# Three fp32r products, GpSimd rows and a longer look-ahead in the first stage of a four-stage kernel

### What is the reference?

```python
def _L0_gnn_ref(x, adj, weight, bias):
    y = jnp.einsum('nm,bmd->bnd', adj, x)
    return jnp.einsum('bnd,do->bno', y, weight) + bias

x = x + _L0_gnn_ref(_layernorm(x), adj, L0_gnn_weight, L0_gnn_bias)
x = x + _L0_ffn_ref(_layernorm(x), L0_ffn_weight)   # fp8 rounding with a scale from the largest |value| of all
x = x + _L1_gnn_ref(_layernorm(x), adj, L1_gnn_Wq, L1_gnn_Wk, L1_gnn_Wv)
x = x + _L1_ffn_ref(_layernorm(x), L1_ffn_W, L1_ffn_b)
```

### Which lines change?

The second product is split: y and the weight each become an fp32r high part and an fp32r low part (high by ScalarE, low by a subtraction on VectorE), and the product is the sum of three fp32r products instead of one fp32 product. The first-norm rows move from VectorE to GpSimd, and are made four units ahead instead of three; VectorE writes the negated mean (`centre`) and the reciprocal for them. Of the second-norm rows ScalarE writes two tiles of four, GpSimd the other two. The negative mean of the second norm moves from VectorE to ScalarE, with two buffers. The bias is added in two halves. The transfers of x stand before those of the attention and MLP weights. The last five units stand outside the loop instead of three.

```diff
@@ -151,6 +151,8 @@
         squares = sb("squares", [P, UT])
         nmean = sb("nmean", [P, UT])
         shift = sb("shift", [P, 4, UT])
+        centre = shift[:, 0]
+        nmean_a = [nmean, sb("nmean_odd", [P, UT])]
         std = sb("std", [P, 4, UT])
         rstd = sb("rstd", [P, 4, UT])
         amax_u = sb("amax_u", [P, UNITS])
@@ -178,7 +180,9 @@
         xn_a = [tiles(buf_n), tiles(buf_w)]
-        y_t = [b[:].rearrange("p (b e n) -> p b e n", b=UB, e=DT) for b in (buf_m, buf_t)]
+        y_t = [[b[part][:].rearrange("p e b n -> p (e b n)").rearrange("p (b e n) -> p b e n", b=UB, e=DT) for part in (0, 1)]
+               for b in (xn_t, qk_t)]
+        gnn_parts = [v_sb[part][:, 0].rearrange("p e d -> p (e d)").rearrange("p (e d) -> p e d", e=DT) for part in (0, 1)]
         wq_sb, wk_sb = (buf_r[:, i * DT * D:(i + 1) * DT * D].rearrange("p (e d) -> p e d", e=DT) for i in (0, 1))
         wv_raw = q_t[:].rearrange("p b e n -> p (b e n)").bitcast(F32)
         xn_b = tiles(buf_n)
...
@@ -350,15 +354,15 @@
                 sp.dma_start(unit(x_all, par), unit(x_rows, par)).then_inc(x_loaded[par], 16)
             sp.dma_start(wv_raw.rearrange("p (e d) -> p e d", e=DT), rows_of(wv_turned)).then_inc(wv_loaded, 16)
             sp.dma_start(ffn_w_sb[:], rows_of(ffn_w)).then_inc(ffn_loaded, 16)
+            with sp.Fori(1, UNITS // 2) as j:
+                for par in range(2):
+                    sp.wait_ge(x_loaded[par], 16 * j)
+                    stand_alone(sp, "sp")
+                    sp.dma_start(unit(x_all, 2 * j + par), unit(x_rows, 2 * j + par)).then_inc(x_loaded[par], 16)
             for dst, src in ((wq_sb, wq), (wk_sb, wk), (adj_nat[:], adj)):
                 sp.dma_start(dst, rows_of(src)).then_inc(att_loaded, 16)
             sp.dma_start(mlp_sb[:], mlp).then_inc(mlp_loaded, 16)
-            with sp.Fori(1, UNITS // 2) as j:
-                for par in range(2):
-                    sp.wait_ge(x_loaded[par], 16 * j)
...
@@ -400,15 +404,37 @@
             pool.wait_ge(gnn_loaded, 32)
+            def first_rows(k):
+                pool.wait_ge(ln_rstd[0], k + 1)
+                if k >= 2:
+                    pool.wait_ge(y_done, UB * (k - 1))
+                for i in range(UT):
+                    ins = pool.tensor_scalar(xn_a[k % 2][:, i, :], x_all[:, UT * k + i, :], centre[:, i:i + 1],
+                                             rstd[:, 0, i:i + 1], ALU.add, ALU.mult)
+                ins.then_inc(ln_rows[0], 1)
+            def last_rows(k):
+                pool.wait_ge(ln_rstd[1], k + 1)
+                for i in range(NT, UT):
+                    ins = pool.tensor_scalar(xn_all[:, UT * k + i, :], x_all[:, UT * k + i, :], nmean_a[k % 2][:, i:i + 1],
+                                             rstd[:, 1, i:i + 1], ALU.add, ALU.mult)
+                ins.then_inc(ln1_late_rows, 1)
             def add_bias(k):
                 pool.wait_ge(ln_rows[0], k + 1)
-                pool.tensor_tensor(unit(x_all, k), unit(x_all, k),
-                                   bias_bc.unsqueeze(1).to_broadcast([P, UT, D]), ALU.add).then_inc(bias_added, 1)
-            add_bias(0)
-            with pool.Fori(1, UNITS) as k:
+                for b in range(UB):
+                    ins = pool.tensor_tensor(half(x_all, k, b), half(x_all, k, b),
+                                             bias_bc.unsqueeze(1).to_broadcast([P, NT, D]), ALU.add)
+                ins.then_inc(bias_added, 1)
+            for k in range(4):
+                first_rows(k)
                 add_bias(k)
+            for k in range(UNITS - 1):
+                last_rows(k)
+                if k + 4 < UNITS:
+                    first_rows(k + 4)
+                    add_bias(k + 4)
...
+            def spread(n, k, par=0):
+                mean_of = nmean_a[par] if n == 1 else nmean
+                if n == 1:
+                    act.wait_ge(x1_added, UB * (k + 1))
+                    act.activation(mean_of[:], sums[:], ACT.Copy, scale=-1.0 / D).then_inc(ln_moments[n], 1)
                 act.wait_ge(ln_moments[n], k + 1)
                 stand_alone(act, "act")
                 for i in range(UT):
                     ins = act.activation(xn_all[:, UT * k + i, :], x_all[:, UT * k + i, :], ACT.Square,
-                                         bias=nmean[:, i:i + 1], accum_out=squares[:, i:i + 1])
+                                         bias=mean_of[:, i:i + 1], accum_out=squares[:, i:i + 1])
                 ins.then_inc(ln_squares[n], 1)
                 act.wait_ge(ln_squares[n], k + 1)
                 act.activation(std[:, n], squares[:], ACT.Sqrt, scale=1.0 / D, bias=eps[:, 0:1]).then_inc(ln_std[n], 1)
@@ -540,7 +570,7 @@
                 act.wait_ge(ln_shift[n], k + 1)
                 stand_alone(act, "act")
-                for i in range(UT):
+                for i in range(NT if n == 1 else UT):
                     ins = act.activation(xn_all[:, UT * k + i, :], x_all[:, UT * k + i, :], ACT.Identity,
                                          scale=rstd[:, n, i:i + 1], bias=shift[:, n, i:i + 1])
                 ins.then_inc(ln_rows[n], 1)
...
             act.wait_ge(consts_ready, 1)
             root(0, 0)
+            act.wait_ge(gnn_loaded, 32)
+            act.copy(gnn_parts[0].rearrange("p e d -> p (e d)"),
+                     gnn_w_sb[:].rearrange("p e d -> p (e d)")).then_inc(weights_high, 1)
             def move_y(k, par, b):
                 act.wait_ge(y_done, UB * k + b + 1)
-                act.copy(y_t[par][:, b].rearrange("p e n -> p (e n)"), psum[:, Y[b], :]).then_inc(y_moved, 1)
+                act.copy(y_t[par][0][:, b].rearrange("p e n -> p (e n)"), psum[:, Y[b], :]).then_inc(y_moved, 1)
             def phase_a(k, par, final=None):
                 nxt2 = final is None or final + 2 < UNITS
-                nxt3 = final is None or final + 3 < UNITS
+                nxt4 = final is None or final + 4 < UNITS
                 if final == UNITS - 1:
                     root(1, k)
                     return
                 if nxt2:
                     move_y(k + 2, par, 0)
-                spread(1, k)
-                if nxt3:
-                    root(0, k + 3)
+                spread(1, k, par)
+                if nxt4:
+                    root(0, k + 4)
                 if nxt2:
                     move_y(k + 2, par, 1)
                 scale_rows(1, k)
...
-                move_y(1, 1, b)
+            for k in range(2):
+                for b in range(UB):
+                    move_y(k, k, b)
+            for k in (2, 3):
+                root(0, k)
             act.wait_ge(wv_loaded, 16)
             act.copy(wv_t[0][:].rearrange("p e d -> p (e d)"), wv_raw).then_inc(weights_high, 1)
             phase_a(0, 0)
-            with act.Fori(0, UNITS // 2 - 2) as j:
+            with act.Fori(0, UNITS // 2 - 3) as j:
                 phase_a(2 * j + 1, 1)
                 phase_a(2 * j + 2, 0)
-            for k in range(UNITS - 3, UNITS):
+            for k in range(UNITS - 5, UNITS):
                 phase_a(k, k % 2, final=k)
             act.wait_ge(prep_done, 1)
...
@@ -788,7 +821,7 @@
                 pe.wait_ge(ln_rows[0], k + 1)
                 for b in range(UB):
                     if after(k, 1):
-                        pe.wait_ge(y_moved, UB * (k - 1) + b + 1)
+                        pe.wait_ge(y_low, UB * (k - 1) + b + 1)
                     for e in range(DT):
                         for m in range(NT):
                             mm = pe.matmul(psum[:, Y[b], e * N:(e + 1) * N],
@@ -798,14 +831,17 @@
             def gnn_part(k, par):
                 for b in range(UB):
-                    pe.wait_ge(y_moved, UB * k + b + 1)
+                    pe.wait_ge(y_low, UB * k + b + 1)
                     if after(k, 1):
                         pe.wait_ge(x1_added, UB * (k - 1) + b + 1)
+                    else:
+                        pe.wait_ge(weights_low, 1)
                     for h in range(NT):
-                        for e in range(DT):
+                        steps = [(e, y, w) for y, w in PRODUCTS for e in range(DT)]
+                        for i, (e, y, w) in enumerate(steps):
                             mm = pe.matmul(psum[:, G[b], h * D:(h + 1) * D],
-                                           y_t[par][:, b, e, h * P:(h + 1) * P], gnn_w_sb[:, e, :],
-                                           start=e == 0, stop=e == DT - 1)
+                                           y_t[par][y][:, b, e, h * P:(h + 1) * P], gnn_parts[w][:, e, :],
+                                           start=i == 0, stop=i == len(steps) - 1)
                     mm.then_inc(gnn_done, 1)
...
@@ -1202,12 +1240,23 @@
             def first_norm(k, par, j):
                 dve.wait_ge(x_loaded[par], 16 * (j + 1))
-                moments(0, k)
-            def first_rows(k, par):
-                if after(k, 2):
-                    dve.wait_ge(y_done, UB * (k - 1))
```

(98 more changed lines are left out.)

### Where does the old version spend its time?

One profiled execution on the slowest core, in us unless ns is written; L12 is line 12 of the kernel. 1 busy time (PEld: TensorE's weight loads), 2 busy tenths in 40 slices (PEclk: granted clock), 3 DMA queues, 4 the chain that ended last, 5 costly groups with the idle time before them and its releaser, 6 DMA issues.

```text
span 486.4 us, 9690 instructions
## 1 busy us (share of the span) xinstructions
PE 427.6 (88%) x2810; PEld 376.0 (77%) x2810; DVE 405.8 (83%) x1112; ACT 322.6 (66%) x780; POOL 255.4 (53%) x262
## 2 busy tenths in 40 slices
PE   6999999999965798999989989899899989288990
PEld 5887787887864598889888989889899988285650
DVE  3889999999889688899998998999988765984751
ACT  1277877877833448787879788777889777064850
POOL 2523233133000485798779979897797555303104
PEclk9899999999978899999999999999999999589995
DMA  8876000000000000101110111101110011200000
GB/s 262 286 203 209 0 0 0 0 0 0 2 0 0 0 2 3 43 2 41 43 43 0 43 43 43 43 0 43 43 43 32 18 38 44 86 3 4 5 0 11
DMA packets 19492, 20.46 MB, mean 42 GB/s; under 512 B 856, under 2 KB 19344, under 8 KB 19344
## 3 DMA queue, kind: packets, MB, share of 16 engines
q1 hardware_dynamic: 18400, 19.38, 12.1%
q10 hardware_dynamic: 688, 0.66, 0.6%
q0 software_dynamic: 384, 0.19, 0.2%
HBM read 11.74 MB, written 8.49 MB: 42 GB/s over the span
## 4 chain that ended last, share of the span: by engine, by line
PE 36%; DVE 35%; issue 12%; ACT 11%; DVEq 2%; POOL 2%; DMA 1%; ACTq 1%; POOLq 0%
DVE stats L1103 7%; PE psum L910 7%; PE psum L899 4%; PE psum L924 4%; PE psum L866 3%; PE psum L794 3%; ACT buf_n L609 3%; DVE amax_u L1226 3%; PE psum L889 3%; DVE x_all L1218 3%; DVE buf_t L1298 3%; ACT q_t L615 2%; ACT qk_t_high L624 2%; DVE mv L1110 2%; PE psum L996 2%
## 5 line engine op out<-in xcount | busy, mean ns | idle before, releaser
L405 POOL TENSOR_TENSOR x_all<-x_all,q_rows 128x1024 f32 (+1 forms) x16 | 38.0, 2374 | 81.2 <-DVE buf_n L1127 43.0
L460 POOL TENSOR_TENSOR rel_low<-buf_r,rel_high 128x256 fp32r<-128x256 f32 x64 | 58.4, 937 | 38.2 <-ACT rel_high L633 37.7
L544 ACT ACTIVATE xn_all<-x_all,shift,rstd (+1 forms) x120 | 62.2, 594 | 1.4 <-DVE shift L1145 1.1
L533 ACT ACTIVATE xn_all<-x_all,nmean (+1 forms) x120 | 59.6, 501 | 1.9 <-DVE nmean L1133 0.5
L1103 DVE BATCH_NORM_STATS2 stats<-x_all 128x6 f32 (+1 forms) x136 | 47.4, 409 | 7.0 <-DMA x_all<-in_x 6.0
L446 POOL TENSOR_TENSOR x_all<-x_all,xn_all (+1 forms) x32 | 41.9, 1332 | 6.7 <-DVE xn_all L1127 4.3
L438 POOL TENSOR_TENSOR q_rows<-buf_t,buf_m 128x512 bf16<-128x512 f32 x28 | 37.4, 1358 | 5.0 <-DVE buf_t L1298 5.0
L609 ACT ACTIVATE buf_n<-x_all,shift,rstd 128x256 f32 (+1 forms) x60 | 31.2, 590 | 12.7 <-DVE shift L1142 12.7
L633 ACT CAST rel_high<-buf_r 128x512 fp32r<-128x512 f32 x32 | 19.9, 621 | 26.5 <-DVE buf_r L1359 26.5
L429 POOL TENSOR_SCALAR buf_m<-buf_m 128x512 f32<-128x512 f32 x28 | 16.7, 615 | 35.3 <-DVE buf_m L1156 35.3
L794 PE MATMUL psum<-adj_t,buf_n 128*128 128x256 f32 x128 | 31.3, 400 | 4.3 <-DVE buf_n L1127 4.3
(11 more groups left out here) (217 smaller groups left out, 1296.5 us busy)
## 6 DMA issues: line engine op xcount, KB each, us to landing
x_all<-in_x SPq DMA_DIRECT2D x16, 512.0 KB, 4.5
out<-x_all SPq DMA_DIRECT2D x16, 512.0 KB, 2.9
mlp_sb<-in_mlp SPq DMA_DIRECT2D x1, 1255.5 KB, 11.1
adj_t<-in_adj_turned ACTq DMA_DIRECT2D x1, 256.0 KB, 4.8
gnn_w_sb<-in_gnn_w ACTq DMA_DIRECT2D x1, 256.0 KB, 6.7
q_t<-in_wv_turned SPq DMA_DIRECT2D x1, 256.0 KB, 8.1
ffn_w_sb<-in_ffn_w SPq DMA_DIRECT2D x1, 256.0 KB, 8.3
buf_r<-in_wq SPq DMA_DIRECT2D x1, 256.0 KB, 8.3
```

The lines of the kernel that those rows point to most:

```text
L405: pool.tensor_tensor(unit(x_all, k), unit(x_all, k), bias_bc.unsqueeze(1).to_broadcast([P, UT, D]), ALU.add).then_inc(bias_added, 1)
L460: ins = pool.tensor_tensor(rel_t[1][:, b, m], rel_32[:, b, m], rel_t[0][:, b, m].bitcast(F32), ALU.subtract)
L533: ins = act.activation(xn_all[:, UT * k + i, :], x_all[:, UT * k + i, :], ACT.Square, bias=nmean[:, i:i + 1], accum_out=squares[:, i:i + 1])
L544: ins = act.activation(xn_all[:, UT * k + i, :], x_all[:, UT * k + i, :], ACT.Identity, scale=rstd[:, n, i:i + 1], bias=shift[:, n, i:i + 1])
```

### How fast was the old version?

| what | value |
|---|---|
| median of 3 runs | 490.4 us |
| profiled execution, its own time | 488.51 us |
| its span, mean granted TensorE clock | 486.4 us, 0.958 |
| busy, 63.0 to 92.6 us (four units) | PE 28.63, DVE 28.52, ACT 22.68, POOL 9.44 us |
| start of the first-norm rows on VectorE, three units in turn | 66.32, 73.72, 81.1 us |
| VectorE begins the statistics of unit 2 | 17.66 us |
| VectorE begins the additions of units 0 and 1 | 22.32 and 30.42 us |
| VectorE begins the additions of units 13, 14 and 15 | 119.48, 125.61 and 131.06 us |
| last reading of a largest value (unit 15) | 137.26 to 138.5 us |

### What was expected?

Stage A was taken as bounded by TensorE and VectorE, 7.4 us a unit: 7.4 - 1.75 + 1.7 = 7.35 us, no gain; later start less the last units' gain, about +2 us on 490.4: 492 us, range 483 to 500.

### Faster or slower?

Change in run time: +1.3%.

The changed kernel takes 496.55 us (median of 16 runs, 492.47 to 500.02) against 490.31 us for the kernel before on the same chip: a ratio of 1.0134, 95% interval 1.0105 to 1.0163. It is slower, by less than 2%. The ratios leave out the few executions in a slower state and aren't quotients of the medians, from which they differ by up to 0.003.

The account below looks back on a forecast made before the run.

Parts of the forecast that it names:

- The stall: VectorE's small negated-mean operation in the stage A loop, of the kind that waited for GpSimd: 0.1 us a unit added.
- The rival that the forecast priced at 8.2 us a unit and 502 us: GpSimd's per-row-operand rows cost twice the count, VectorE's small operations wait behind them every unit; slower by over 2%: chance 0.16.
- The gain from taking the mean away: VectorE in stage A loses the mean, 1.17 us for four columns ending with GpSimd's bias addition; counted as 0.45 us.
- The forecast's case for 485 us: Stage A loop: if the stalls vanish with the mean and low parts hide, 6.9 us a unit gives 485 us.
- Bounded twice: Stage A: TensorE and VectorE both busy about 28.6 of 29.6 us over four units; a change must shorten both.
- The start: First units: low parts of units 0 and 1 precede unit 2's statistics, bias additions follow rows; 4 to 5 us later.
- the last units: End of stage A, no first norm left on VectorE: TensorE's 6.7 us instead of 7.2, giving back 2 to 3 us.
- GpSimd's load: GpSimd per unit: six tiles of rows at 0.4 us or so and 2.7 us of bias, 5 us.

### Why was the prediction right, and which of its steps were wrong?

The forecast was 492 us, 483 to 500, most likely within 2%; measured were 496.55 us, 1.3% slower. The verdict and the range held; the time was 4.5 us low, and that it came so near is partly luck: in the loop two larger errors stood against each other.

**Main cause.** The changed kernel is slower because VectorE, which sets the pace of the first stage, got a new small instruction that waits for GpSimd. It is a tensor_scalar on four columns that negates the mean for GpSimd; it takes 1.27 us on average in the loop instead of 0.17 us, beginning beside the second of GpSimd's two bias additions of a unit and ending with it. Written as a one-element tensor_reduce with a negated result, and nothing else changed, it took 0.16 us while the same additions ran, a unit went from 7.78 to 6.76 us, and the first stage ended 10.6 us earlier. The ratio to the kernel before was 1.0134 with the tensor_scalar and 0.9876 with the reduce, each measured on a chip of its own. Even without that edit the changed kernel has one unit, unit 1, in which the instruction slips in ahead of the second addition and takes 0.17 us; that unit takes 6.74 us. The page "SBUF — State Buffer" of the Trainium skill, section "Who interferes with whom", says that VectorE and GpSimd share one pair of SBUF ports under an exclusive lock, that tensor_scalar can take that pair when its operands meet certain conditions, and that tensor_reduce never contends on this chip. The two forms of the instruction, 1.27 and 0.16 us beside the same GpSimd work, agree with it.

**The stall was named and mis-sized.** The forecast saw that this instruction was "of the kind that waited for GpSimd" and added 0.1 us a unit; it cost 1.1 us. The profile before had the size. The mean took 1.17 us in unit 1 as in the loop, where GpSimd's bias addition ran beside it, and 0.17 us in unit 0, where none did:

```profile
24.78 0.17 DVE L1133 TENSOR_SCALAR nmean<-sums 128x4 f32<-128x4 f32 x1
...
30.70 2.35 POOL L405 TENSOR_TENSOR x_all<-x_all,q_rows 128x1024 f32 x1 [6.25 <-DVE buf_w L1127]
...
31.91 1.17 DVE L1133 TENSOR_SCALAR nmean<-sums 128x4 f32<-128x4 f32 x1
```

The forecast used that hold for what the mean would give back, and not for what its successor would cost. The bias additions, 2.5 us a unit, follow GpSimd's rows and fall just where VectorE finishes the moments. The rival that the forecast priced at 8.2 us a unit and 502 us had this wait in it, in every unit, but together with GpSimd rows at twice the count of 0.4 us a tile; the wait came, the rows took 0.54 us.

**The gain from taking the mean away was too small.** The forecast counted 0.45 us, which makes 7.25 us for a unit without stalls. The gap from the additions to the statistics shrank from 1.1 us to 0.4 us, so the gain was 0.7 us, and without the stall a unit took 6.76 us. That explains about half of the 0.5 us; which terms hold the rest wasn't followed up. The error partly cancels the one of the stall: 7.35 us forecast, 7.78 measured. The forecast's case for 485 us, 6.9 us a unit if the stalls vanish, is close to what the kernel did once the stall was gone.

**"Bounded twice" was wrong.** TensorE's busy 28.63 of 29.6 us was read as a bound of its own. With the product put back to fp32 in the changed kernel, TensorE, now never idle, did the same two fp32 products in 6.83 us a unit: before the change it had 0.6 us of slack behind a VectorE at 7.4 us. So the split product made the engine lighter that wasn't the bound (its 24 matmuls start 0.12 us apart, 2.9 us against 3.4 us) and put 1.37 us of low parts on the one that was. Undoing it alone gave a ratio of 0.9856, about what freeing the small instruction alone gave: VectorE's unit grows beyond the 7.4 us of before only with both the low parts and the hold in it.

**The start held, the last units didn't.** The forecast was 4 to 5 us for the later start, from the low parts and the bias additions, and the loss was 5.0 us. Taking the low parts of unit 1 behind the statistics of unit 2 won back 2.7 us of it at unit 1. Another 1.3 us was the held instruction, which the forecast didn't count here: with the reduce in its place the start was 3.6 us late. The last units were to give back 2 to 3 us and gave 0.5 us. The forecast had missed that the diff puts the weight-rounding steps behind the wait for ScalarE's root; with them back in front, the stretch from unit 13 to unit 15 took 10.9 instead of 13.7 us, and the units from 11 to 15 gave back 3.3 us (23.1 against 26.4 us); the kernel, on another chip, took 1.0024 (0.9988 to 1.0059) of the kernel before. So the order of these steps is what the forecast of the last units lacked.

**GpSimd's load** was forecast at 5 us a unit and measured 5.8 us (1.09 for the late rows, 2.16 for the first rows, 2.54 for the bias), below the pace, so this didn't count.

Open: whether the savings of the reduce, of the reordered start and of the weight steps add up, since the kernel with all three also had GpSimd subtract, at 1.22 us a tile instead of 0.55 us, and took 1.0332 of the kernel before.

### What carries over to other kernels?

When work moves to GpSimd, list VectorE's small instructions that will run beside it, and give each its held duration and not its own; here a one-element reduce did the same work without being held. Before making an engine lighter, ask whether it is the bound: an engine that is busy 97% of the time by the profile may still have slack if its instructions are paced by another's, and work that the lighter form moves elsewhere is paid there. Steps that fill a wait have their place in the order for that reason; moving the wait ahead of them exposes them.

### What did the runs show of the hardware?

- GpSimd's tensor_scalar on 128 x 256 fp32 with two per-row operands took 0.55 us with add and multiply, and 1.22 us with subtract and multiply, the only difference in the instruction. In the kernel with the subtraction, GpSimd's other tensor_scalar of the same size, still with add, took 0.56 us.
- VectorE's instructions fared differently beside GpSimd's tensor_tensor: a 128 x 4 tensor_scalar was held up to 1.3 us; a reciprocal (0.18 us), a reduce (0.16 us) and a subtraction with one input in PSUM (0.69 us for 512 columns) weren't. The tensor_scalar ended with GpSimd's addition each time it was held. A 128 x 4 tensor_tensor with both inputs in SBUF took 0.54 us in unit 0 and 0.72 us in unit 12 of the changed kernel, each time until a pair of GpSimd's additions ended, and 0.16 or 0.17 us in the other units.
- TensorE's fp32 matmuls of 256 columns took 6.83 us for the 32 records of a unit when fed without waits, which is 27.3 us for four units. The kernel before shows 28.63 us of busy time for four such units, 1.3 us more for the same work.
- In the changed kernel TensorE ran out of work for 2.3 us in unit 14 (130.1 to 132.3 us). The granted clock was then 0.5, that is 1.2 GHz, from 133 to 136 us, in which fp32r matmuls started 0.21 us apart instead of 0.12. With the weight steps in front that idle time was 1.4 us and the clock stayed at 1.00.
